# Six transformer layers: the layer loop written out on every engine

## The diff under test

In each of the five engine programs of `layers` the hardware loop over the layers becomes a Python loop: the program holds six copies of a layer, with the layer number a constant in each. The loops inside a layer (sequences, MLP chunks) stay loops on the engines. No operation, buffer or wait on data is added or left out.

```diff
         @block.sync
         def _(sp):
-            with sp.Fori(0, DEPTH) as layer:
+            for layer in range(DEPTH):
                 sp.wait_ge(M["residual"], finished(layer, 0))
...
-            with pool.Fori(0, DEPTH) as layer:
+            for layer in range(DEPTH):
                 one_layer(layer)
...
             fuse(0, 0)
             fuse(0, 1)
-            with pe.Fori(0, DEPTH) as layer:
+            for layer in range(DEPTH):
                 one_layer(layer)
...
             tables()
             take_fused(0)
-            with dve.Fori(0, DEPTH) as layer:
+            for layer in range(DEPTH):
                 one_layer(layer)
...
             take_fused(0)
-            with act.Fori(0, DEPTH) as layer:
+            for layer in range(DEPTH):
                 one_layer(layer)
```

## The computation

```python
for i in range(DEPTH):                                   # DEPTH = 6
    x = attn_layer(shift_tokens(x), Wqkv[i], q_scale[i], k_scale[i], Wo[i]) + x
    x = ffn_layer(shift_tokens(x), ln_g[i], ln_b[i], W1[i], b1[i], W2[i], b2[i]) + x

def attn_layer(x, Wqkv, qs, ksc, Wo):                    # 16 heads of 64, windows of 32 tokens
    q, k, v = heads(x @ Wqkv)
    q, k = rotary(l2norm(q) * qs, scale), rotary(l2norm(k) * ksc, 1 / scale)
    return merge(local_attention(q, k, v)) @ Wo          # a window sees itself and the one before

def ffn_layer(x, g, bln, W1, b1, W2, b2):
    a, gate = split(layer_norm(x) * g + bln) @ W1 + b1
    return a * gelu(gate) @ W2 + b2                      # 2 x 341 hidden
```

## Baseline

| what | before |
|---|---|
| median of 3 runs | 3955.82 us (3955.14 to 3956.96) |
| profiled execution | 3954.04 us, its span 3952.2 us |
| instructions in the trace | 155056 |
| TensorE busy | 3794.1 us (96%) |
| VectorE busy | 3129.7 us (79%) |
| ScalarE busy | 2953.3 us (75%) |
| GpSimd busy | 2526.3 us (64%) |
| TensorE busy in 1190 to 1740 us (about one layer) | 539.90 us of 550.00 |
| granted TensorE clock there | 1.00 |

### Profiler output for the unedited kernel

One profiled execution on the slowest core, in us unless ns is written; L12 is line 12 of the kernel. 1 busy time (PEld: TensorE's weight loads), 2 busy tenths in 40 slices (PEclk: granted clock), 3 DMA queues, 4 the chain that ended last, 5 costly groups with the idle time before them and its releaser, 6 DMA issues. The chain is left out here.

```text
span 3952.2 us, 155056 instructions
## 1 busy us (share of the span) xinstructions
PE 3794.1 (96%) x61339; PEld 2390.2 (60%) x61339; DVE 3129.7 (79%) x4956; ACT 2953.3 (75%) x6593; POOL 2526.3 (64%) x2418
## 2 busy tenths in 40 slices
PE   7997897999999999999999999999999999999998
PEld 4665684666645666546666456666466665566664
DVE  6886556899957999758999579998489996699984
ACT  6984215888877888868888768887688887688885
POOL 4552334788826888627888358887288884488870
PEclk9999998999999999999999999999999999999999
DMA  2000000000000000000000000000000000000001
GB/s 77 0 0 1 0 0 1 0 5 0 0 23 2 0 5 0 1 23 1 2 3 0 23 2 0 5 0 1 23 1 0 5 0 23 2 0 5 0 1 44
DMA packets 12396, 27.95 MB, mean 7 GB/s; under 512 B 2460, under 2 KB 6728, under 8 KB 11344
## 3 DMA queue, kind: packets, MB, share of 16 engines
q1 hardware_dynamic: 12240, 25.72, 1.9%
HBM read 23.62 MB, written 2.10 MB: 7 GB/s over the span
## 5 line engine op out<-in xcount | busy, mean ns | idle before, releaser
L971 POOL TENSOR_TENSOR w_t<-w_t 128x512 f32<-128x512 f32 x768 | 978.3, 1283 | 517.8 <-DVE w_t L1274 517.8
L1274 DVE TENSOR_TENSOR w_t<-banks,w_tab 128x512 f32<-128x512 f32 x1536 | 955.9, 684 | 239.1 <-ACT w_sq L1411 230.4
L987 POOL TENSOR_TENSOR w_t<-w_t,w_rn 128x512 f32<-128x512 f32 x768 | 784.3, 1042 | 252.4 <-ACT w_rn L1460 252.4
L1067 PE MATMUL banks<-w_qk,w_xs 128*128 128x512 f32 x1536 | 825.1, 620 | 3.5 <-issue 2.4
L1087 PE MATMUL banks<-w_vo,w_xs 128*32 128x256 f32 x12288 | 822.3, 385 | 4.9 <-ACT w_us L1404 4.9
L1075 PEld LDWEIGHTS banks<-ident,w_t 128*128 128x128 f32 x3072 | 380.3, 140 | 427.8 <-issue 409.1
L1404 ACT ACTIVATE w_us<-banks 128x512 f32<-128x512 f32 x768 | 456.8, 595 | 160.8 <-PE banks L1087 156.0
L1075 PE MATMUL banks<-ident,w_t 128*128 128x128 f32 x3072 | 461.7, 273 | 19.7 <-POOL w_t L987 10.3
L1087 PEld LDWEIGHTS banks<-w_vo,w_xs 128*32 128x32 f32 x12288 | 321.5, 109 | 246.3 <-issue 81.0
L1311 DVE TENSOR_REDUCE w_ss<-w_sq 128x16 f32<-128x1024 f32 x384 | 465.0, 1211 | 0.0
L992 POOL TENSOR_TENSOR w_pr<-w_pr,w_rl 128x512 f32<-128x512 f32 x384 | 402.3, 1048 | 55.8 <-ACT w_rl L1465 55.8
(11 more groups left out here) (178 smaller groups left out, 5973.0 us busy)
## 6 DMA issues: line engine op xcount, KB each, us to landing
w_qk<-w_qk_in SPq DMA_DIRECT2D x7, 1024.0 KB, 4.8
w_v<-w_v_in SPq DMA_DIRECT2D x7, 512.0 KB, 5.6
w_o<-w_o_in SPq DMA_DIRECT2D x7, 512.0 KB, 6.4
m_w<-m_w_in SPq DMA_DIRECT2D x6, 342.0 KB
xT<-x_in SPq DMA_DIRECT2D x4, 512.0 KB, 6.0
out<-kept SPq DMA_DIRECT2D x8, 256.0 KB, 2.4
m_w<-m_w_in SPq DMA_DIRECT2D x6, 171.0 KB
r_tab<-r_tab_in SPq DMA_DIRECT2D x1, 512.0 KB
```

The lines of the kernel that those rows point to most:

```text
L971: nc.gpsimd.tensor_tensor(v1, v1, v2[:, :, ::-1, :], ALU.add).then_inc(S["added"], 1)
L987: nc.gpsimd.tensor_tensor(v1, v1, rn[j % 2][:, i * HALF:(i + 1) * HALF].unsqueeze(2) .broadcast_to([P, HALF, WD]), ALU.mult).then_inc(S["n ...
L1067: nc.tensor.matmul(banks[:, i, :], x[:], wqk[:, i * INNER + hh * C:i * INNER + (hh + 1) * C], start=True, stop=True).then_inc(S["qk"], 1)
L1274: nc.vector.tensor_tensor(dst[j % 2][:, i * C:(i + 1) * C].rearrange("p (h d) -> p h d", d=WD), src, tab[:, 2 * t + cs, i * WD:(i + 1) * W ...
```

## On the chip

About level: a run takes 0.49% less time than it did.

| what | after |
|---|---|
| median | 3935.03 us (3933.54 to 3939.89, 5 runs); before, run beside it, 3955.14 us |
| ratio to before | 0.9951, 95% interval 0.9937 to 0.9966: 0.5% faster |
| profiled execution | its span 3933.0 us |
| instructions in the trace | 153845 |
| TensorE busy | 3784.9 us (96%) |

The account below looks back on a forecast made before the run. The prediction took TensorE to bound the kernel where the change acts; 3955.8 - 2.4 us, with about a microsecond either way for stalls that move, gave 3953 us, range 3941 to 3962.

Parts of the forecast that it names:

- the work inside a layer would not gain from the folded constants: TensorE's back-to-back steps inside a layer: constant layer numbers leave the step of about 7.1 us, some nine tenths of a layer, unchanged.
- the other engines would add nothing, or a little against it: VectorE, ScalarE and GpSimd would fetch more code with a copy per layer, but wait for TensorE in most steps.
- The feared 2 us in each of five layers: Strongest opposing case: three other engines stall on new code at a layer's head and tail; 3964 us; slower by over 0.2%: 0.12.
- TensorE need not fetch more code: TensorE's instruction queue: its 1.90 MB looks like code already fetched anew in every layer, so copies need not add fetches.
- the other three would: VectorE, ScalarE and GpSimd would fetch more code, reaching new code six times rather than once.
- the five branches back cost 2.4 us: TensorE's wait ahead of the first projection, once per layer reached by a branch: 2.4 us in all, removed by the change.
- the larger waits without a releaser: TensorE's waits before the first transposes (9.4 us, six times) and within the probabilities' matmuls (16.6 us, 16 times): both stay.
- stalls which move: Stalls shifted elsewhere in the kernel by the change: an allowance of about a microsecond either way in the sum.

## Looking back

### Why the prediction was wrong

The kernel became 20 us faster (3955.14 to 3935.03 us, ratio 0.9951), where 3953 us was forecast, in a range of 3941 to 3962. The main cause: TensorE stopped in the pipeline's drain in every layer for code that had not arrived, and at most of these stops its granted clock fell to half; 17.4 us of the 19.0 by which the layers became shorter lie in these drains. TensorE went on 1.20 to 1.50 us behind the end of the instruction packet each time. Writing out the loop moved the borders between the fetched blocks of code, and in five of six layers the stop was gone. That this layout is the better one is luck: nothing in the edit aims at it. With all loops kept and TensorE's code only moved by 192 instructions, the kernel took 3934.93 us; moved by 256, so that the borders fell where they had been, 3958.79 us.

**That the work inside a layer would not gain from the folded constants: right.** Turns 2 to 14 of the sequence loop, 2217.5 us over the six layers, changed by +0.2 us. TensorE keeps its matmuls back to back there, and the register work runs beside them.

**That the other engines would add nothing, or a little against it: right in size.** With their four loops written out and TensorE's kept the kernel took 3954.35 us (ratio 0.9999, 0.9989 to 1.0009); with TensorE's alone, 3937.09. The feared 2 us in each of five layers did not come (on top of 3953.4 us they would have made 3963 us; the prediction wrote 3964). That TensorE need not fetch more code was right, too: the instruction queue whose packets its stops follow moved 1.90 MB before and 1.75 MB after. That the other three would is not seen in any queue: the only other instruction queue moved 0.33 MB before and 0.31 MB after.

**That the five branches back cost 2.4 us: right mechanism, somewhat small.** The idle time ahead of the first projection showed 0.3 to 0.7 us, but the interval from the last weight load of a layer through the second of the next fell by 0.5 to 1.0 us in each of five layers, 3.5 us together. The idle time that a view shows at a branch is only the part that the matmuls in flight do not cover. The Trainium skill, "Runtime: NRT & Kernel Launch", section "Instruction fetch mechanics", holds that a taken branch to code outside what is held waits for a fetch; this trace agrees: each of these five first loads started 1.84 to 1.98 us behind the end of a packet of instructions, and the wait cost about 0.7 us each.

**That the larger waits without a releaser belong to loops that stay, and so stay themselves: this step failed.** The one before a layer's first transposes did stay (9.4 us before, 9.6 after). But the 16.6 us within the probabilities' matmuls were put down to where they lie, at the entry of the sequence loop and behind its exit, and after the change they were 5.5 us. With all loops kept and the code 192 instructions further on they were 3.9 us. They belong to the borders between blocks of code, and an edit ahead of them can move these. The trace before the change could have told: in the drain the stop stood in the middle of 28 matmuls, after the 22nd, where the engine waits for no data, and after the same one in all six layers.

Whether a border costs anything seems to depend on how fast TensorE gets there, which no run tested: of the 93 stops in the traces of all eight kernels that are over 0.5 us and end 1.20 to 1.59 us behind a packet of instructions, 82 stand in the 28 to 32 small matmuls on the probabilities, which come shortly behind 64 pairs of a load and a matmul in 0.92 us, nine in the groups of 16 value matmuls, and two ahead of a 512-column projection. The Trainium skill, "Runtime: NRT & Kernel Launch", section "Instruction fetch mechanics", calls the cost of crossing a block's border mostly hidden; here that held for most of the 16 or 17 blocks of a layer, and not for this one, with 1.5 to 2.0 us in each of six layers.

**That a stall costs its own length: missing from the sum.** A drain took 17.3 to 17.7 us without the stop, 19.0 to 19.8 with the stop at full clock, and 20.8 to 22.6 where the granted clock fell to half (0.50 for 3.4 to 6.8 us, beginning within 1.5 us of the end of the stop; 1.2 GHz in place of 2.4). Before the change that happened in four of six layers, after it in none. The stop is thus about 2 us, and the clock that it loses another 1.5 to 3. The Trainium skill, "TensorE: Matmul & The Clock Gate", part 1, has the clock follow how busy the engine has lately been; the trace agrees in direction: in the layers, each fall came at such a stop. In layer 2 TensorE had also stood still for 1.24 us just ahead of the 64 score matmuls; the drains without the later stop have that wait too (1.25 us in layer 2 after the change), and no fall.

**That stalls which move come to about a microsecond either way: too small.** Each written-out layer has its borders at other places, so the six layers draw six layouts. Five of the changed kernel's drains improved; one (layer 1, counted from 0) stopped after the 24th of the 28 matmuls for 1.56 us, and took 19.3 us. New stops of up to 2 us appeared in the first steps and in the last sequence (+3.3 and +1.9 us over all), others went from the loop's first turn (-3.4 us). The drains' -17.4 us decided.

What stays open: how far ahead the fetch runs, and so which border will stall, is not settled by these runs. That the stop is a wait for code is shown by its moving with the code and by its end, which keeps its distance to the end of a packet of instructions; what TensorE does in the 1.2 to 1.6 us between the two is not shown. A layer written out with its borders put back into the drain was not run.

### What to carry to other kernels

When an engine stops in the middle of a group that waits for no semaphore, at the same instruction in every turn, look at the instruction queue before the data: a shift of the code by some hundred instructions may be the whole remedy. Before an edit to a long program is credited with half a per cent, run the old program with its code moved, and a control moved by a whole block, with the padding where the engine is idle. Read the stretch in question in the trace as well as the total time, since padding can cost more than it shows to gain.

### What the runs showed of the hardware that had not been expected

- Increments of a semaphore alone on TensorE's queue, 190 in a row, took 51 ns each by the record and started about 0.15 us apart (637.0 to 665.9 us), so that 190 of them put off the kernel by 25.7 us; 94 recorded small matmuls in the same place took 5.2 us.
- After a packet of instructions ends, TensorE needs 1.20 to 1.59 us until it goes on: so at all 93 stops of this kind in the eight traces, with packets of 0.88 to 1.56 us.
- A loop of 1213 recorded instructions on TensorE ran 13 further turns without a packet of instructions, while every pass through a layer fetched its blocks anew, 17 of them in layer 1 before, so that six written-out copies moved no more instructions than the loop (1.75 and 1.90 MB).
